# Two graph layers on eight cores: scores of two heads at a time, rests of the split on GpSimd, and a second layer whose leaky pass stands in PSUM

## The chip, the cores and the metric

The kernel runs on the 8 cores of one Trainium2 chip. Each core takes one of the eight batches; the cores exchange nothing. The metric is the device time of the slowest core in microseconds; the profile is that of the slowest core of one execution.

## The reference, cut to what matters

`x` is 2048 nodes by 256 features on each core, `adj` a 2048 x 2048 matrix of zeros and ones that all cores share.

```
# layer 0: attention, softmax within each chunk of 256 keys, chunks summed
q, k, v = x @ W.T + b                  # 4 heads of 64
scores = clip(q @ k.T / 8, -10, 10);  scores[adj == 0] = -10
ctx = sum over 8 chunks of softmax(scores[chunk]) @ v[chunk]
y = layernorm(ctx @ Wo.T + bo + x) * gamma + beta
x1 = layernorm(x + y)
# layer 1: graph attention over all 2048 nodes
h = x1 @ W;  s1, s2 = h @ a1, h @ a2
e = leaky_relu(s1[:, None] + s2[None, :], 0.2) + (1 - adj) * -1e9
out = layernorm(x1 + softmax(e) @ h)
```

Nearly f32 accuracy is kept by splitting: an f32 number is written as a 16-bit value ("hi") and a 16-bit rest ("lo"), and a product takes three 16-bit matmuls (hi hi, hi lo, lo hi). Where that is not done, TensorE multiplies in f32, which it does in more passes.

## The kernel before, in words

The kernel writes out every engine's queue by hand: one function per engine (`sync`, `gpsimd`, `scalar`, `vector`, `tensor`) issues its instructions in order, and semaphores count what is done. An engine that waits holds up all that stands behind the wait. The names below are functions inside those queues, with the lines that the profile shows.

**Start.** The four weights are loaded and transposed on TensorE (`weight_T`, L1107), all before the first projection. For each of four blocks of 512 nodes x is transposed and split (`xT`, `xT_rest` L758), and Q, K and V are projected with three matmuls for each product (`split_mm`, L1128). Q and K are evicted by ScalarE (`qk_value`, L566) and VectorE (`qk_rest`, L768) in pieces of 64 partitions: hi and lo of one head stand in the two halves of the 128 partitions. SP swaps the halves of K into a second tensor by DMA (`swap_k`, L343). The adjacency arrives by DMAs from GpSimd's queue (`load_adj`), is transposed on TensorE (`transpose_adj`, L1120) and becomes `limit`, plus or minus the clip bound (`make_limit` on ScalarE, L555), eight parts for each block.

**Attention** (`attend` of every engine) takes query blocks n = 0..3 of 512 queries; in each, 32 steps: 4 heads by 8 chunks of 256 keys (two key tiles of 128). A step is
- `score` (L1172): 4 matmuls of 128 x 512, two for each key tile, with K and with the swapped K against Q; hi and lo stand in the contraction rows, so two matmuls hold all products. S has two buffers.
- `clip` on VectorE (L793): max with the lower bound, min with `limit`, S to `probs`, 128 x 1024.
- `exps` on ScalarE (L578): exp in place.
- the rests of the split probabilities: tile 0 of a chunk on VectorE (`rest`, L800) in chunks 0, 3, 6; tile 1 on GpSimd (L430) in chunks 0, 1, 3, 4, 6, 7. So 9 of 16 key tiles are split; the other 7 stay f32.
- `pv`, three steps behind the scores (LAG = 3): probabilities times V with a column of ones. A split tile is three matmuls for each of four query tiles (L1198 to L1200), an f32 tile one f32 product (L1202).
- `recip` and `scale` on VectorE (L812, L827) divide by the chunk's sum; `accumulate` on GpSimd (L424) adds to `ctxs`.

Between the steps of block n stand those of block n-1 that follow: output projection (`mix_T`, `mix_project`), output bias and residual (`residual_bo`, `residual_beta` on GpSimd), two layer norms, gamma and residual on GpSimd (L287, L293), the transposed x1 (`x1T`), and `make_mask` (L604, ScalarE), which rescales `limit` for layer 1. The place of each is a table from step number to function (`pe_mix`, `dve_mix`, `pool_mix`).

**Layer 1** first makes h for all nodes and a running maximum over 16 key tiles (`run_max`, L916, VectorE), eight steps of which are done ahead for the second block (RUN_AHEAD = 8), the rest two in each step. Then 4 blocks of 8 steps k, each of two key tiles: `leaky` on ScalarE (L643) writes leaky(s1 + s2) to `gprobs` in SBUF, up to eight steps ahead; `shift` on TensorE makes mask (identity times `limit`, L1269) minus row maximum (L1271) in two PSUM banks, 4 matmuls; VectorE adds both (L1020, 128 x 1024); ScalarE takes the exp (L680); GpSimd the rest (L243); `gat_sum` three steps later multiplies with h, 24 matmuls (L1291 to L1293).

Of the kernel before, what the change touches and what calls it, by code (L numbers as in the profile page):

```python
# [21 lines left out]
ALU = mybir.AluOpType  # L22
# [7 lines left out]
P = 128  # L30
WS = 64.0
# [3 lines left out]
def adj_resnorm_kernel(nc, x, adj, Wq, bq, Wk, bk, Wv, bv, Wo, bo, gamma, beta, W1, a1, out):  # L35
# [23 lines left out]
    DVE_REST = (0, 3, 6)  # L59
    POOL_REST = (0, 1, 3, 4, 6, 7)  # L60
    SPLIT_TILES = sorted([KT * j for j in DVE_REST] + [KT * j + 1 for j in POOL_REST])
    OSB = 3
    LAG = 3
# [8 lines left out]
    with ExitStack() as ctx:  # L72
# [3 lines left out]
        def sem(name):  # L76
# [6 lines left out]
        Q = sb("Q", [P, NB, H, BLK], F16)  # L83
        K1 = sb("K1", [P, H, N], F16)
        K2 = sb("K2", [P, H, N], F16)
# [3 lines left out]
        probs = sb("probs", [P, 4, KT, BLK], F32)  # L89
        prest = sb("prest", [P, 8, BLK], F16)  # L90
        g_prest = prest[:, :, :].rearrange("p (k i) c -> p k i c", i=KT)
# [11 lines left out]

        osb = sb("osb", [P, OSB, NT, DH], F32)
        rz = sb("rz", [P, 2, NT], F32)
# [9 lines left out]

        s12 = sb("s12", [P, MT, 2], F32)
# [5 lines left out]
        floor = sb("floor", [P, 2], F32)  # L122
# [9 lines left out]
        k1f = K1[:, :, :].rearrange("p a b -> p (a b)").bitcast(F32)  # L132
        k2f = K2[:, :, :].rearrange("p a b -> p (a b)").bitcast(F32)
        s1row = k1f[:, 0:2 * BLK].rearrange("p (i q) -> p i q", i=2)
        gprobs = [probs[:, i, :, :] for i in range(4)]
        gprobs += [k1f[:, (2 + 2 * i) * BLK:(4 + 2 * i) * BLK].rearrange("p (i c) -> p i c", i=KT) for i in range(3)]
        gprobs += [k2f[:, 4 * BLK:6 * BLK].rearrange("p (i c) -> p i c", i=KT)]
        GP = len(gprobs)
        GR = 4
        run = k2f[:, 0:BLK]  # L140
        ones = k2f[:, BLK:BLK + P]
        onesb = k2f[:, BLK + P:BLK + P + P // 2].bitcast(BF16)
        s1diag = k2f[:, 2 * BLK:3 * BLK].rearrange("p (t c) -> p t c", t=NT)
        mdiag = k2f[:, 3 * BLK:4 * BLK].bitcast(BF16).rearrange("p (i t c) -> p i t c", i=2, t=NT)


        pbf = probs[:, :, :, :].rearrange("p s i c -> p (s i c)").bitcast(BF16).rearrange(
            "p (s i c two) -> p s i c two", s=4, i=KT, two=2)[:, :, :, :, 1]
# [19 lines left out]
        O = ctx.enter_context(nc.psum_tensor("O", [P, 2, BLK], F32))  # L168
        C = ctx.enter_context(nc.psum_tensor("C", [P, 2, BLK], F32))
# [1229 lines left out]
```

## Time and profile before

| | us |
|---|---|
| median of 3 runs (546.26 to 565.26) | 547.82 |
| the profiled execution | 547.32 |
| its span on the slowest core | 545.5 |
| TensorE busy | 484.2 (89%) |
| VectorE busy | 451.6 (83%) |
| ScalarE busy | 362.2 (66%) |
| GpSimd busy | 327.9 (60%) |

Shares are those of the span. Matmuls are pipelined, so busy time of TensorE can count a matmul's way through the array; differences of starts in the timeline give what one costs the next. In the profile PE is TensorE, DVE VectorE, ACT ScalarE, POOL GpSimd.

### The profile page before, as it was taken

To read this page: it belongs to the slowest core of one execution; us is meant where nothing else is said; L and a number is where in the kernel's file an instruction comes from. 1 tells how busy PE (TensorE), PEld (TensorE's weight loads), DVE (VectorE), ACT (ScalarE), POOL (GpSimd) and SP (SyncE) were. 2 spreads that over 40 slices of the span, in tenths; PEclk is the share of its full clock that TensorE was granted. 3 is DMA by queue.
4 is the path that set the end of the run, shared out by engine and by line. 5 is a ranking of instruction groups with operands and counts; after the bars stand their busy time and mean duration, and the time that the engine had idled before them with its cause. 6 is when DMAs were issued, how large, how long until landed. Compare 5 with 4: busy or idle time off the path is not lost.

```text
span 545.5 us, 11939 instructions; the slowest of 8 cores (540.3 to 545.5 us)
## 1 busy us (share of the span) xinstructions
PE 484.2 (89%) x4808; PEld 371.2 (68%) x4808; DVE 451.6 (83%) x810; ACT 362.2 (66%) x449; POOL 327.9 (60%) x356
## 2 busy tenths in 40 slices
PE   4999799999999998999799999988245999999993
PEld 3556477788878876887677886776221777777773
DVE  2588899989999999999989999988888779784623
ACT  3578744885778874779576777455258686969750
POOL 0234574767887968879667879965103455545560
PEclk9999999999999999999799999999565899999998
DMA  6995991000000025004110000020000000100002
GB/s 187 136 159 120 174 154 40 2 1 2 1 3 1 3 78 78 2 2 56 24 49 32 2 1 2 1 79 1 39 0 0 2 1 1 40 0 20 22 1 77
DMA packets 19414, 21.73 MB, mean 40 GB/s; under 512 B 1440, under 2 KB 17824, under 8 KB 19360
## 3 DMA queue, kind: packets, MB, share of 16 engines
q0 software_dynamic: 7488, 8.39, 11.2%
q1 hardware_dynamic: 11872, 12.59, 8.4%
q8 instruction: 38, 0.62, 0.5%
q14 instruction: 16, 0.13, 0.1%
HBM read 23.07 MB, written 2.10 MB: 46 GB/s over the span
## 4 chain that ended last, share of the span: by engine, by line
PE 53%; DVE 26%; issue 8%; ACT 7%; DMA 4%; POOL 2%; SPq 1%; POOLq 0%; ACTq 0%; DVEq 0%
PE S L1172 10%; DVE probs L793 9%; PE O L1202 9%; PE S L1292 5%; PE S L1291 5%; PE S L1293 5%; PE S L1128 4%; DVE prest L800 3%; PE O L1269 3%; PE O L1271 3%; DVE osb L827 3%; DMA K<-K 2%; ACT Q L566 2%; ACT probs L578 2%; PE C L1128 2%
## 5 line engine op out<-in xcount | busy, mean ns | idle before, releaser
L578 ACT ACTIVATE probs<-probs,lift 128x1024 f32<-128x1024 f32 x128 | 146.6, 1147 | 92.4 <-DVE probs L793 91.3
L793 DVE SCALAR_TENSOR_TENSOR probs<-S,limit 128x1024 f32<-128x1024 f32 x128 | 155.4, 1215 | 8.2 <-PE S L1172 7.7
L430 POOL TENSOR_TENSOR prest<-probs 128x512 f16<-128x512 f32 x96 | 104.7, 1091 | 59.3 <-ACT probs L578 59.1
L1172 PE MATMUL S<-Q,K 128*128 128x512 f16 x512 | 132.1, 381 | 3.5 <-DVE probs L793 2.2
L1202 PEld LDWEIGHTS O<-V,probs 128*128 128x128 f32 x896 | 124.0, 192 | 14.8 <-POOL prest L430 4.0
L1202 PE MATMUL O<-V,probs 128*128 128x65 f32 x896 | 127.2, 276 | 1.9 <-POOL prest L430 1.1
L424 POOL TENSOR_TENSOR ctxs<-ctxs,osb 128x256 f32<-128x256 f32 x112 | 89.6, 800 | 7.7 <-DVE osb L827 5.1
L1198 PE MATMUL O<-V,probs 128*128 128x65 f16 x576 | 77.7, 194 | 6.5 <-DVE osb L827 5.3
L1199 PE MATMUL O<-V,probs 128*128 128x64 f16 x576 | 78.1, 195 | 0.0
L1200 PE MATMUL O<-V,prest 128*128 128x65 f16 x576 | 77.2, 193 | 0.0
L1198 PEld LDWEIGHTS O<-V,probs 128*128 128x128 bf16 x576 | 65.4, 117 | 14.0 <-DVE prest L800 4.4
L1293 PE MATMUL S<-V,prest 128*128 128x257 f16 x256 | 70.2, 274 | 0.0
L1172 PEld LDWEIGHTS S<-Q,K 128*128 128x128 f16 x512 | 44.7, 99 | 37.1 <-DVE probs L793 3.0
L243 POOL TENSOR_TENSOR prest<-probs 128x1024 f16<-128x1024 f32 x16 | 30.3, 1893 | 54.1 <-ACT probs L680 54.1
L1199 PEld LDWEIGHTS O<-V,probs 128*128 128x128 bf16 x576 | 54.5, 98 | 4.7
L800 DVE TENSOR_TENSOR prest<-probs 128x512 f16<-128x512 f32 x48 | 55.0, 1146 | 1.8 <-ACT probs L578 1.8
L1200 PEld LDWEIGHTS O<-V,prest 128*128 128x128 f16 x576 | 54.8, 99 | 0.0
L827 DVE TENSOR_TENSOR osb<-O,rz 128x256 f32<-128x256 f32 x112 | 47.5, 424 | 3.8
L243 POOL TENSOR_TENSOR prest<-K 128x1024 f16<-128x1024 f32 x16 | 30.3, 1893 | 26.0 <-ACT K L680 26.0
L1292 PE MATMUL S<-V,probs 128*128 128x256 f16 x128 | 35.9, 281 | 0.0
L604 ACT ACTIVATE limit<-limit,floor 128x1024 bf16<-128x1024 bf16 x32 | 35.9, 1135 | 0.0
L1291 PE MATMUL S<-V,probs 128*128 128x257 f16 x128 | 35.7, 279 | 0.0
(154 smaller groups left out, 909.7 us busy)
## 6 DMA issues: line engine op xcount, KB each, us to landing
limit<-adj POOLq DMA_DIRECT2D x12, 512.0 KB, 17.5
xin<-x SPq DMA_DIRECT2D x5, 512.0 KB, 4.5
K<-K SPq DMA_DIRECT2D x8, 256.0 KB, 6.2
Q<-x1t SPq DMA_DIRECT2D x4, 512.0 KB, 3.2
out<-x1t SPq DMA_DIRECT2D x3, 512.0 KB, 3.0
probs<-x SPq DMA_DIRECT2D x2, 512.0 KB, 12.1
Q<-adj POOLq DMA_DIRECT2D x4, 256.0 KB, 6.3
x1t<-x SPq DMA_DIRECT2D x1, 512.0 KB, 9.8
```

What stands on the lines that cost most here:

```text
L424: pool.tensor_tensor(dst, dst, osb[:, t % OSB, :, :], ALU.add).then_inc(summed, 1)
L430: pool.tensor_tensor(prest[:, rest_slot(s, 1), :], probs[:, s % 4, 1, :], pbf[:, s % 4, 1, :], ALU.subtract).then_inc(pool_rest_made, 1)
L578: act.activation(probs[:, s % 4, :, :], probs[:, s % 4, :, :], ACT.Exp, scale=1.0 / SC, bias=lift[:, 0:1]).then_inc(exped, 1)
L793: dve.scalar_tensor_tensor(probs[:, s % 4, :, :], S[:, s % 2, :, :], -CLIP, limit[:, j * KT:(j + 1) * KT, blk(n)], ALU.max, ALU.min).then_ ...
L800: dve.tensor_tensor(prest[:, rest_slot(s, 0), :], probs[:, s % 4, 0, :], pbf[:, s % 4, 0, :], ALU.subtract).then_inc(rest_made, 1)
L827: dve.tensor_tensor(dst, o_step(t)[0], rz[:, t % 2, :].unsqueeze(2).to_broadcast([P, NT, DH]), ALU.mult).then_inc(o_scaled, 1)
L1172: last = pe.matmul(S[:, s % 2, i, :], lhsT=K[:, h, m * P:(m + 1) * P], rhs=Q[:, n, h, :], start=r == 0, stop=r == 1)
L1198: pe.matmul(o, lhsT=hi, rhs=Vp[:, m, 0, h, :], start=i == 0, stop=False)
L1199: pe.matmul(o[:, 0:DH], lhsT=hi, rhs=Vp[:, m, 1, h, 0:DH], start=False, stop=False)
L1200: last = pe.matmul(o, lhsT=rest, rhs=Vp[:, m, 0, h, :], start=False, stop=i == KT - 1)
L1202: last = pe.matmul(o, lhsT=probs[:, s % 4, i, cols], rhs=V[:, m, h * DV:(h + 1) * DV], start=i == 0, stop=i == KT - 1)
L1293: last = pe.matmul(acc[:, 0:F + 1], lhsT=lo, rhs=Vg[:, m, 0, 0:F + 1], start=False, stop=end)
```

## The change

Six parts are made together.

1. **Scores of two heads at a time.** Q and K are kept as hi and lo tensors, 128 partitions holding two heads of 64. A step is one key tile of 128 for two heads: three passes (hi hi, lo hi, hi lo) of two matmuls, the first on partitions 0 to 63, the second on 64 to 127, each to its own PSUM bank. The swapped K and its DMAs go. Evictions of Q and K have 128 rows, two for each where there were four. There are still 32 steps in a block, now run in 16 slots of two steps; one clip and one exp (128 x 1024) a step stay.
2. **Rests on GpSimd.** 11 of 16 tiles are split (0, 2, 3, 4, 6, 8, 10, 11, 12, 13, 14), all their rests (128 x 1024, both heads) on GpSimd, two slots ahead of `pv`. One `recip`, `scale` and `accumulate` serve two heads (128 x 512). Probabilities have 6 buffers, the value sums three PSUM banks in turn. Gamma moves from GpSimd to VectorE.
3. **Output bias on TensorE**: a seventh matmul of each projection, ones times a row with bo in two parts; `residual_bo` goes.
4. **Order of the start**: transposes of Wv and Wo behind the first projection, four of the eight adjacency parts and the last V projection inside attention. Work that follows block n is spread so that layer norm 1 and `x1T` of block n-1 fall in block n+1; projections share one PSUM bank.
5. **No mask rescaling**: `run_max` takes min(limit, s2), the add takes min(limit, 0). `make_mask` goes.
6. **Leaky in PSUM**: `leaky` writes to the bank, TensorE adds minus the maximum there (one matmul a tile in place of two), VectorE adds the mask from SBUF in two halves. RUN_AHEAD is 2. `shift`, the adds and `gat_sum` are cut in halves that alternate.

The diff, cut to its core:

```diff
-    DVE_REST = (0, 3, 6)
-    POOL_REST = (0, 1, 3, 4, 6, 7)
-    LAG = 3
+    SPLIT_TILES = (0, 2, 3, 4, 6, 8, 10, 11, 12, 13, 14)
+    LAG = 2
+    SLOTS = 6
...
-        RUN_AHEAD = 8
+        RUN_AHEAD = 2
...
-            RUN_AT[k], left = left[:2], left[2:]
+            RUN_AT[k], left = left[:2 + (k < 4)], left[2 + (k < 4):]
...
@@ gpsimd @@
-                pool.tensor_tensor(prest[:, rest_slot(s, 1), :], probs[:, s % 4, 1, :], pbf[:, s % 4, 1, :],
-                                   ALU.subtract).then_inc(pool_rest_made, 1)
+            def rest(t):
+                if tile(t) in SPLIT_TILES:
+                    pool.wait_ge(exped, t + 1)
+                    pool.tensor_tensor(prest[:, t % SLOTS, :, :], probs[:, t % SLOTS, :, :], pbf[:, t % SLOTS, :, :],
+                                       ALU.subtract).then_inc(pool_rest_made, 1)
...
+                for u in range(SLOT):
+                    p = n * SLOT + u
+                    if p > 0:
+                        rest(2 * p - 1)
+                    if not first and u in pool_first:
+                        pool_first[u](n - 1)
+                    if p > LAG:
+                        accumulate(p - LAG - 1)
...
+                    rest(2 * p)
...
             for n in range(1, NB - 1):
                 load_adj(n)
+            split_v(2)
...
@@ scalar @@
-                if k >= GP:
-                    wait_used(act, k - GP)
...
+                if k > 0:
+                    act.wait_ge(g_added, 2 * (k - 1) + i + 1)
...
+                act.activation(O[:, i, :], s1row[:, n % 2, :], ACT.Prelu, bias=s12[:, m, 1:2], alpha=SLOPE).then_inc(g_leaky, 1)
...
                     if k + 1 < NB * CH:
-                        leaky(k + 1)
-                    act.wait_ge(g_added, k + 1)
+                        leaky(k + 1, 0)
+                    act.wait_ge(g_added, 2 * k + 2)
                     act.activation(gprobs[k % GP], gprobs[k % GP], ACT.Exp, scale=1.0 / GS, bias=g_lift[:, 0:1]).then_inc(g_exped, 1)
+                    if k + 1 < NB * CH:
+                        leaky(k + 1, 1)
...
@@ vector @@
+                    if p > LAG:
+                        recip(p - LAG - 1)
+                        scale(p - LAG - 1)
...
+                    clip(n, 2 * u)
...
+                    clip(n, 2 * u + 1)
...
+            def g_add(k, i):
+                n, j = divmod(k, CH)
+                dve.wait_ge(g_shift, 2 * k + i + 1)
+                dve.scalar_tensor_tensor(gprobs[k % GP][:, i, :], limit[:, j * KT + i, blk(n)], 0.0, O[:, i, :],
+                                         ALU.min, ALU.add).then_inc(g_added, 1)
...
@@ tensor @@
-                for i in range(KT):
-                    m = j * KT + i
-                    for r, K in enumerate((K1, K2)):
-                        last = pe.matmul(S[:, s % 2, i, :], lhsT=K[:, h, m * P:(m + 1) * P], rhs=Q[:, n, h, :],
-                                         start=r == 0, stop=r == 1)
+                passes = ((0, 0), (1, 0), (0, 1))
+                for kk, qk in passes:
+                    for e in range(2):
+                        rows_e = slice(e * DH, (e + 1) * DH)
+                        last = pe.matmul(S[:, t % 2, e, :], lhsT=K[rows_e, kk, o, m * P:(m + 1) * P],
+                                         rhs=Q[rows_e, n, qk * FT + o, :],
+                                         start=(kk, qk) == passes[0], stop=(kk, qk) == passes[-1])
...
+                for u in range(SLOT):
+                    p = n * SLOT + u
+                    score(n, 2 * u, no_wait=p == 0)
...
+                    score(n, 2 * u + 1, no_wait=p == 0)
...
+                    if p >= LAG:
+                        pv(2 * (p - LAG))
+                        pv(2 * (p - LAG) + 1)
...
+                if t == 2 and n < NB - 1:
+                    pe.wait_ge(mix_read, n * 2 + 1)
...
-                if k < NB * CH:
-                    shift(k)
-                if k >= GLAG:
-                    gat_sum(k - GLAG)
+                for h in range(2):
+                    if k < NB * CH:
+                        shift(k, h)
+                    if k >= GLAG:
+                        gat_sum(k - GLAG, h)
```

## Rows read from the trace of the kernel before

**Rows 1.** By stretch: length, busy us of PE, PEld, DVE, ACT, POOL; clock; DMA.
```profile
58.70:129.60 70.90, 66.95 (x792) 51.94 (x789) 67.72 (x111) 45.23 (x42) 45.59 (x52) 1.00 0.39 64
129.60:202.00 72.40, 71.66 (x868) 58.34 (x867) 67.72 (x128) 56.06 (x57) 60.97 (x64) 1.00 0.03 8
202.00:287.60 85.60, 79.86 (x919) 64.07 (x916) 80.74 (x135) 59.70 (x61) 64.19 (x73) 0.96 0.24 45
287.60:367.70 80.10, 76.24 (x889) 60.49 (x886) 76.05 (x140) 51.88 (x53) 65.96 (x70) 1.00 0.05 15
367.70:412.40 44.70, 23.79 (x150) 16.73 (x146) 37.56 (x84) 20.95 (x53) 8.73 (x13) 0.73 0.03 12
412.40:536.00 123.60, 119.53 (x901) 89.25 (x902) 82.14 (x148) 90.76 (x134) 64.25 (x38) 0.95 0.04 14
```

**Rows 2.** Groups by line and shape, attention: xcount | busy us, mean ns | idle before.
```profile
L793 DVE SCALAR_TENSOR_TENSOR probs<-S,limit 128x1024 f32<-128x1024 f32 x128 | 155.4, 1215 | 8.2 <-PE S L1172 7.7
L578 ACT ACTIVATE probs<-probs,lift 128x1024 f32<-128x1024 f32 x128 | 146.6, 1147 | 92.4 <-DVE probs L793 91.3
L1172 PE MATMUL S<-Q,K 128*128 128x512 f16 x512 | 132.1, 381 | 3.5 <-DVE probs L793 2.2 <-DMA K<-K 0.7
L800 DVE TENSOR_TENSOR prest<-probs 128x512 f16<-128x512 f32 x48 | 55.0, 1146 | 1.8 <-ACT probs L578 1.8
L827 DVE TENSOR_TENSOR osb<-O,rz 128x256 f32<-128x256 f32 x112 | 47.5, 424 | 3.8
```

**Rows 3.** Timeline in block 2: the longest VectorE rest, and GpSimd beside it.
```profile
257.18 4.72 DVE L800 TENSOR_TENSOR prest<-probs 128x512 f16<-128x512 f32 x1 [0.88 <-ACT probs L578]
...
259.09 1.26 POOL L293 TENSOR_TENSOR r<-r,xin 128x512 f32<-128x512 f32 x1
```

**Rows 4.** Timeline of TensorE in attention, block 2: start us, us, instruction.
```profile
237.97 1.90 PE L1202 MATMUL O<-V,probs 128*128 128x65 f32 x16
239.71 1.03 PE L1172 MATMUL S<-Q,K 128*128 128x512 f16 x4
...
240.57 0.19 PE L1198 MATMUL O<-V,probs 128*128 128x65 f16 x1
...
241.30 1.02 PE L1172 MATMUL S<-Q,K 128*128 128x512 f16 x4
242.16 0.33 PE L1202 MATMUL O<-V,probs 128*128 128x65 f32 x2
...
243.45 0.61 PE L1120 MATMUL C<-identb,WTh 128*128 128x128 bf16 x8
```

**Rows 5.** The start: timeline of TensorE, and the group of VectorE's evictions of Q.
```profile
6.46 2.18 PE L1107 MATMUL S<-ident,Q 128*128 128x128 f32 x8
...
12.47 1.11 PE L1107 MATMUL S<-ident,Q 128*128 128x128 f32 x4 [0.44 <-DMA Q<-L_gnn_Wo]
...
24.78 0.59 PE L1128 MATMUL S<-xTh,WTh 128*128 128x512 f16 x2 [1.31 <-DVE xTl L758]
...
34.77 0.59 PE L1128 MATMUL S<-xTh,WTh 128*128 128x512 f16 x2 [1.16 <-DVE xTl L758]
...
L768 DVE SCALAR_TENSOR_TENSOR Q<-S,bqk,Q 64x512 f16<-64x512 f32 x16 | 12.0, 750 | 10.0 <-ACT Q L566 9.8
```

**Rows 6.** Layer 1: two rows of TensorE's timeline, then groups by line and shape.
```profile
442.56 0.27 PE L1291 MATMUL S<-V,K 128*128 128x257 f16 x1
...
445.21 0.59 PE L1269 MATMUL O<-limit,identb 128*128 128x512 bf16 x2
...
L243 POOL TENSOR_TENSOR prest<-K 128x1024 f16<-128x1024 f32 x16 | 30.3, 1893 | 26.0 <-ACT K L680 26.0
L293 POOL TENSOR_TENSOR r<-r,xin 128x512 f32<-128x512 f32 x6 | 7.7, 1276 | 0.0
L643 ACT ACTIVATE K<-K,s 128x512 f32<-128x512 f32 x32 | 21.1, 706 | 0.0
L916 DVE SCALAR_TENSOR_TENSOR C<-limit,s,C 128x512 f32<-128x512 bf16 x42 | 31.6, 753 | 0.9
```

More of the change, by code:

```diff
@@ L509, in split_v @@
                 last.then_inc(v_split, 1)
-            for n in range(0, NB - 1):
-                split_v(n)
+            split_v(0)
+            split_v(1)
             pool.wait_ge(x_in[NB - 1], 16)
@@ L690, in _ @@
             xT_value(0)
-            for i in range(4):
-                weight_value(i)
+            weight_value(0)
+            weight_value(1)
             act.wait_ge(bias_made, 1)
@@ new lines, in y_last_residual, with mix_stats2 @@
+            def y_last_residual(g):
+                dve.wait_ge(ln_rstd[0], g + 1)
+                dve.wait_ge(res_made, (g + 1) * 2)
+                for t in range(NT):
+                    dve.wait_ge(y_mult, NB - 1 + t + 1)
+                    dve.scalar_tensor_tensor(r1[:, t, :], r1[:, t, :], rs[:, 1, t:t + 1], x1t[:, t, :],
+                                             ALU.mult, ALU.add).then_inc(y_last, 1)
+            def mix_stats2(g, *tiles):
+                for t in tiles:
+                    if g < NB - 1:
+                        dve.wait_ge(y_made, g * 2 + t // 2 + 1 + AHEAD)
+                    else:
+                        dve.wait_ge(y_last, t + 1)
+                    stats(1, t)
@@ L1159, in v, with score @@
                 last.then_inc(v_psum, 1)
-            def score(n, s, head=False):
+            def score(n, s, no_wait=False):
                 t = n * STEPS + s
-                h, j = s // CH, s % CH
-                if isinstance(n, int) and h == 0 and j * KT % NT == 0:
-                    pe.wait_ge(k_swapped, (j * KT // NT + 1) * 32 + AHEAD)
-                if not head:
+                m, o = tile(t), t % STEPS // MT
+                if n == 0 and o == 0 and m % NT == 0:
+                    pe.wait_ge(k_split, m // NT + 1 + AHEAD)
+                if not no_wait:
@@ L1259, in shift @@
-            def shift(k):
+                    if p >= LAG:
+                        pv(2 * (p - LAG))
+                        pv(2 * (p - LAG) + 1)
+                    if n > 1 and u in (1, 2):
+                        x1T(n - 2, u - 1)
+                    if not first and u in pe_mix:
+                        pe_mix[u](n - 1)
+                    if n < NB - 1 and u in adj:
+                        transpose_adj(n + 1, adj.index(u))
+                    if u == 12:
+                        mix_T(n, 0)
@@ L1262, in shift, with prime @@
+            def prime():
+                for i in range(KT):
+                    last = pe.matmul(O[:, i, :], lhsT=identb[:, :], rhs=limit[:, 0, blk(0)], start=True, stop=True)
+                last.then_inc(g_primed, 1)
+            def shift(k, i):
                 n, j = divmod(k, CH)
-                if j == 0:
+                if j == 0 and i == 0:
                     pe.wait_ge(mdiag_made, n + 1)
-                    pe.wait_ge(mask_made, (n + 1) * CH)
-                if k >= 1:
-                    pe.wait_ge(g_added, k)
@@ L1268, in shift @@
[L1268 to L1275 removed]
+                pe.wait_ge(g_leaky, 2 * k + i + 1)
+                pe.matmul(O[:, i, :], lhsT=onesb, rhs=mdiag[:, n % 2, :, :].rearrange("p t c -> p (t c)"),
+                          start=False, stop=True, skip_group_check=True).then_inc(g_shift, 1)
```

756 lines of the change are left out of this document (394 added, 362 removed).

## The prediction

> **What bounds the kernel now.** I read the table of busy time by stretch first [rows 1]. Attention of layer 0 runs from the first score matmul at 58.71 us to the last value matmul at 367.7, in four query blocks of 70.9, 72.4, 85.6 and 80.1 us: 309 us of the span of 545.5. In block 1 (129.6 to 202) TensorE is busy 71.66 of 72.40 us, VectorE 67.72, GpSimd 60.97: TensorE sets the pace and VectorE is just behind. Blocks 2 and 3 do the same work in 13 and 8 us more; there VectorE is busy 80.74 and 76.05 us, more than TensorE needs for the work of a block. The list of groups says why: the 48 VectorE rests (L800) take 1146 ns on average for 128x512, while the timeline has one that took 4.72 us, from 257.18 on, while GpSimd ran one SBUF operation after another [rows 2, 3]. The clip (L793), twice the size and read from PSUM, takes 1215 ns on average. So VectorE loses time in the rests, and I read part of the extra 13 and 8 us as theirs.
>
> The timeline of TensorE gives the price of a step's parts by differences of starts [rows 4]: four score matmuls 0.86 us (239.71 to 240.57), so 0.216 each; a value step of two split tiles 0.73 (240.57 to 241.30); of two whole f32 tiles 1.74 (237.97 to 239.71); of one of each 1.29 (242.16 to 243.45).
>
> Before attention, each block of x takes 10.0 us (24.78 to 34.77), and what each waits for at its start is xTl on VectorE, which stands behind four 64-row evictions of 750 ns [rows 5]. Layer 1 runs from 412.4 to 536 with TensorE at 119.5 of 123.6 [rows 1]; a step is 2.65 us of value matmuls (442.56 to 445.21) and 4 x 0.216 of shift, 3.5 in all [rows 4, 6].
>
> **The change, part by part.** The sum is made against the profiled execution: 547.32 us, of which the span is 545.5; the runs shown have a median of 547.82, so the two stand for each other.
>
> *Start.* The transposes of Wv and Wo go behind the first projection, which now waits for Wo's transposes at 12.47; Wq's and Wk's are done at 8.64 [rows 5]; I take 3.5 us of the 3.8 between (at least 0). The eight 64-row evictions of a block on each of ScalarE and VectorE become four of 128 rows. By the price of 128x512 between 424 ns for 256 columns and 1215 for 1024 [rows 2], 1.03 ns a column, an eviction is 0.69 us, so 3.0 us become 1.4 ahead of xTl. Then TensorE is the limit: 24 matmuls of 0.216, 24 of 0.11 (2.65 / 24), some 0.9 of transposes, 8.7 us. Three blocks gain 1.3 each, 4 us. The last block keeps four of its eight adjacency parts and leaves its V projection to attention: 4.5 us earlier, of which 4.4 (24 x 0.11 and four parts) come back as TensorE work in block 0. The K swaps go; all scores together waited 0.7 us for them [rows 2], so this is worth nothing by itself. First score at about 46.7 (58.7 - 3.5 - 4 - 4.5): minus 12.
>
> *Attention, TensorE.* A step keeps its size (1024 score columns, exp 1147 ns, clip 1215), but holds one key tile of two heads. Before: 4 matmuls, 0.864 us. After: 3 passes of 2 matmuls with 64 contraction rows, the two on separate halves of the partitions and in separate PSUM banks. No row shows such a pair. If both share the array at one time a step is 3 x 0.216 = 0.648, if not, 6 x 0.216 = 1.296. I take 0.648, because nothing that the two read or write is common, and keep 1.296 as a rival. That is 6.9 us less in a block of 32 steps. Eleven tiles of 16 are split, not nine: per head and block 3 x 0.73 + 3 x 1.29 + 2 x 1.74 = 9.54 us become 3 x 0.73 + 5 x 1.29 = 8.64, times four heads 3.6 us. The bias matmuls cost 4 x 0.11. TensorE: block 1 from 72 to 62.
>
> *Attention, VectorE.* Twelve rests a block go (13.8 us in block 1 at 1146 ns); 32 scales of 424 ns become 16 of 0.69, gaining 2.5; layer-norm gains one 128x1024 product with gamma (1.2) and small shifts. VectorE falls from 67.7 to about 53 a block. Also gone are the long rests of blocks 2 and 3.
>
> *Attention, GpSimd* takes this over. 22 rests of 128x1024 a block at 1893 ns (the same form as L243 [rows 6]) are 41.6 us, 14 sums of 128x512 at 1.28 (L293) 17.9, residuals 4 x 1.28 and the layer norm's roots, some 2.5: 67 us, and in block 2 the issues of eight DMAs, some 3 us. It reads only what ScalarE finished at least half a slot before; the values of a pair are due two slots later, some 3 us after the last rest is normally made, so backlogs of 3 us are hidden and only the mean counts. GpSimd is then the longest of the three (67 against 62 and 53). With 3 us a block for the uneven slots (projections fall in two, where TensorE has 1.3 + 2 x 1.29 + 14 x 0.11 = 5.4 us) I take 67 for block 0 (no mix, but V and four adjacency parts), 70, 73 and 70, plus 2 for the last two pairs: 282 against 309, minus 27. Bounds: 263 if only TensorE counted (65, 62, 62 and 60, with the same 3 a block and 2); 300 if the backlog showed in each of the 24 slots that hold two rests, where GpSimd has 2 x 1.89 + 1.28 = 5.06 us for a slot of 4.3.
>
> *Moved and added waits.* GpSimd's split of V for block 2 now stands behind eight adjacency DMA issues; those values are first due in slot 6 of attention, some 20 us later, so the slots ahead hide it. SP loads each residual a block early, where nothing behind it is due soon. The second pair of projections waits for VectorE's read of the first, since both share a bank; the next scores are queued behind it on TensorE. The read stands ahead of the slot's clips and is over some 1.5 us into the slot, the projections come at 3.9; without that cover it would cost 0.7 us in each of three blocks.
>
> *Between the layers* (44.7 us, VectorE busy 37.6 of it [rows 1]). Six running-max steps of 753 ns (L916) move into the loop and the last split of h behind the row maximum; the layer norm of the last block drops a normalising step. The half mask goes from ScalarE, which is not on this chain. The added two pairs at the end wait for norm and transposes of block 2. I take minus 3 (0 to minus 7).
>
> *Layer 1.* Two of four shift matmuls go: 0.43 us of 3.5 a step, at most 13.8 us in 32 steps. But leaky now writes the bank that the add must first empty. One half's circle is leaky 0.71 (L643), a shift that lasts 0.38 (as L1172's 381 ns), an add of 0.69, the exp of 1.15 which stands ahead of the next leaky on ScalarE, and hand-overs: 3.1 us. VectorE has two adds of 0.69 for one of some 1.2, and two or three running-max steps of 0.753: 2.9 to 3.6 us a step for 21 steps; row maximum and layer norm, for which each step had 3.5 - 1.2 - 2 x 0.753 = 0.8 us of slack, now stand in the circle. Queued behind a late add are exp, the next leaky and with it TensorE, whose value matmuls stand behind the shift in order. I take 0: two slow blocks pay for two quicker ones. Bounds minus 12 and plus 13.
>
> Sum: 547.3 - 12 - 27 - 3 + 0 = 505.
>
> **Rivals.** *Change of mode*: TensorE goes from 64-row to 128-row work and back in each of 64 slots. A 65-column matmul lasts 0.19 us while its followers start 0.03 apart (24 in 0.73) [rows 4]; if the array must run empty, 128 times 0.16 us are 20 us. GpSimd's lead hides a few: 505 + 17 = 522. For it: every slot has both kinds. Against: nothing in the trace shows a change of mode.
>
> The Trainium skill's "TensorEngine Tiling (Array Packing)", Key Properties, speaks for it: a change of tiling mode, not merely of tile, drains TensorE. No run here shows the price.
>
> *The circle in layer 1* decides: 3.9 us a step for 3.5, plus 13: 518. For it: the three durations that make 3.1 us leave no slack for the extra work. Against: extra work falls in five steps of eight at most.
>
> *The pairs do not overlap* (the other side). A step costs 1.296 us: 32 x 0.432 - 3.6 = 10.2 us more TensorE in a block, 81 to 83 us where TensorE is the limit, some 331 us for attention: 505 + 50 = 555, slower than before. It decides from 0.11 us on top of 0.216 a pass, where 6 passes in 64 slots eat the 42 us that TensorE gains. For it: the trace has no two matmuls at one time. Against: disjoint rows and banks.
>
> The Trainium skill, "TensorE: Matmul & The Clock Gate", Part 3 (packing small matmuls), speaks against this rival: it has matmuls on different row groups running at one time. No row here shows a pair of them.
>
> **Chances.** Forecast 0.57, mode 0.17, circle 0.13, no overlap 0.10, the remaining 0.03 a stall I do not see. The forecast's own range is 488 to 521 (attention's bounds, 486 to 523, little cut); the range to hold 8 in 10 reaches over mode and circle: 488 to 532. About 2% (11 us) can be told from no change: faster below 537, slower above 559. Faster 0.85 (the first three, less a joint miss), same 0.07 and slower 0.08, which share the pairs that do not overlap and the unseen stall.
>
> **What would show it.** Right: two score matmuls with nearly one start, steps of about 0.65 us; first score near 47; slots of 4.2 to 4.5 us with GpSimd busy over 90%; no VectorE operation of several us; steps of 3.1 to 3.7 in layer 1. Wrong: score starts 0.216 apart throughout; a gap at each change between scores and values; TensorE waiting for rests; TensorE waiting for leaky in most steps of layer 1.

## The result, and the profile after

The kernel after the change takes 516.46 us (median of 4 runs, 515.31 to 518.13), the kernel before beside it 547.82: a ratio of 0.944, 95% interval 0.940 to 0.948. That is 31 us less, where 42 had been forecast. Some executions run several per cent longer, the cores of a die at a lower clock than the others; times and ratios here leave them out (of the four of the kernel before, one of 565.26 us). The profiled execution took 517.14 us; its slowest core (core 4) has a span of 515.4. Cut at the places of the prediction's sum, except for the start of layer 1:

| stretch of the slowest core | before | forecast | after |
|---|---|---|---|
| up to the first score matmul | 58.7 | 46.7 | 51.1 |
| attention, to the last value matmul | 309.1 | 282 | 293.5 |
| from there to layer 1's first shift matmul | 41.0 | 38 | 41.6 |
| from there to layer 1's last value matmul | 128.4 | 128.4 | 120.5 |
| rest | 8.3 | 8.3 | 8.7 |

So 4.4 us of the start and 11.5 of attention are missing. The other misses depend on the cut. By the first shift matmul (408.82 us before), 3.6 us are missing between the layers, and layer 1 gave 7.9 that were not forecast. The cut of [rows 1], 412.4, is VectorE's first add, L1020 in the kernel before:

```profile
407.00 5.51 DVE L916 SCALAR_TENSOR_TENSOR C<-limit,s,C 128x512 f32<-128x512 bf16 x7
412.42 1.22 DVE L1020 TENSOR_TENSOR probs<-probs,O 128x1024 f32<-128x1024 f32 x1
```

In the kernel after, the first add (L1079) starts at 386.76. By this cut the time between the layers went from 44.6 to 42.2 us, minus 2.4 where 3 had been forecast, and layer 1 from 124.8 to 119.9, minus 4.9 where nothing had been.

The busy time by stretch of the kernel after, with attention cut at the first score of each block and of the last slot (329.4), answers to [rows 1]:

```profile
51.10:125.30 74.20, 68.46 (x917) 50.34 (x918) 62.70 (x76) 49.73 (x47) 57.33 (x43) 0.95 0.36 56
125.30:193.00 67.70, 67.70 (x983) 51.16 (x982) 58.41 (x92) 47.10 (x47) 65.21 (x44) 1.00 0.09 18
193.00:264.10 71.10, 68.90 (x992) 51.82 (x992) 59.60 (x96) 50.45 (x53) 70.43 (x52) 1.00 0.20 39
264.10:329.40 65.30, 62.64 (x867) 46.57 (x868) 56.06 (x91) 41.37 (x44) 62.78 (x42) 1.00 0.06 18
329.40:344.60 15.20, 11.01 (x154) 9.54 (x151) 5.98 (x13) 5.79 (x8) 12.15 (x10) 0.73 0.09 36
344.60:386.10 41.50, 23.63 (x148) 16.93 (x146) 33.27 (x83) 13.36 (x45) 6.97 (x10) 0.75 0.03 13
386.10:506.60 120.50, 109.29 (x850) 82.62 (x850) 90.26 (x198) 89.48 (x134) 64.24 (x38) 0.95 0.04 14
```

Block 1 is TensorE's: 67.70 of 67.70 us busy, GpSimd 65.21. Block 2 is GpSimd's: 70.43 of 71.10. The forecast had 67, 70, 73 and 70 us and 2 at the end. Blocks 1 to 3 came out at 67.7, 71.1 and 69.5 (65.3 and a last slot of 4.2), 4.7 us better. Block 0 is 7.2 worse, and the end of attention 11.0 instead of 2. That attention's shortfall sits in these two places is what the experiments start from.

The groups that answer to [rows 2] and the long rest of [rows 3]:

```profile
L449 POOL TENSOR_TENSOR prest<-probs 128x1024 f16<-128x1024 f32 x88 | 168.8, 1930 | 17.1 <-ACT probs L600 16.8
L1257 PE MATMUL S<-Q,K 64*128 64x512 f16 x768 | 96.0, 382 | 3.8 <-DVE probs L815 3.8
```

768 score matmuls keep TensorE busy for 96.0 us, where 512 took 132.1. The 88 rests take 1.93 us each on GpSimd, near the 1893 ns that priced them. A slot's work on TensorE shows in its timeline by differences of starts, here one slot with mixed value steps and one with two split tiles:

```profile
308.89 1.47 PE L1257 MATMUL S<-Q,K 64*128 64x512 f16 x12
310.29 0.20 PE L1284 MATMUL R<-V,probs 128*128 128x65 f16 x1
...
313.12 1.47 PE L1257 MATMUL S<-Q,K 64*128 64x512 f16 x12
314.52 0.20 PE L1284 MATMUL R<-V,probs 128*128 128x65 f16 x1
...
316.09 1.47 PE L1257 MATMUL S<-Q,K 64*128 64x512 f16 x12
```

Two score steps take 1.40 us to the first value matmul (1.296 by the forecast), two mixed value steps 2.83 (2.58), two of split tiles 1.57 (1.46): slots of 4.23 and 2.97. Seven of the first fifteen slots of block 3 have one of these lengths; the others carry more work or wait, 3.43 to 5.77 us. Each change from scores to values or back costs 0.1 us: twelve score matmuls at 0.216 a pair need 1.296, 48 value matmuls 0.03 apart 1.46 (0.73 for 24 in [rows 4]).

At the start, TensorE's timeline shows the gained time waiting for a load:

```profile
9.68 0.60 PE L1212 MATMUL S<-xTh,WTh 128*128 128x512 f16 x2 [1.08 <-DVE WTl L755]
...
17.59 1.97 PE L1222 MATMUL R<-ident,x1t 128*128 128x128 f32 x8 [3.80 <-DMA x1t<-x]
```

```profile
15.40:22.20 6.80, 4.61 (x15) 2.77 (x16) 2.37 (x3) 1.02 (x1) 3.21 (x4) 0.50 0.82 197
```

The first projection starts at 9.68 us instead of 13.37. But the transposes of x's block 1, at 17.23 before, start at 17.59: they wait 3.80 us for the load. While TensorE stood idle the granted clock fell to 0.50, the lower of its two levels (1.2 and 2.4 GHz), and the next block of x starts 11.0 us later, at 28.58. The block from there on takes 8.7 us, as forecast.

In block 0, slots 8 to 11 take 4.9, 6.1, 9.5 and 5.0 us. VectorE's timeline there, and GpSimd's:

```profile
84.54 2.00 DVE L883 SCALAR_TENSOR_TENSOR s1diag<-rows,s1diag 128x256 f16<-128x256 f32 x1
...
89.87 2.07 DVE L891 SCALAR_TENSOR_TENSOR rows<-s1diag,ident,rows 128x256 f16<-128x256 f16 x1
...
94.97 4.81 DVE L763 TENSOR_TENSOR xin<-x1t,cTl 128x256 f32<-128x256 f32 x4
```

```profile
84.30 1.95 POOL L449 TENSOR_TENSOR prest<-probs 128x1024 f16<-128x1024 f32 x1
...
89.77 1.89 POOL L449 TENSOR_TENSOR prest<-probs 128x1024 f16<-128x1024 f32 x1 [1.03 <-ACT probs L600]
...
95.18 3.99 POOL L449 TENSOR_TENSOR prest<-probs 128x1024 f16<-128x1024 f32 x2 [1.04 <-ACT probs L600]
```

Three small preparations, products of layer 1's weights among them, last as long as the GpSimd rests beside them; of the four products two took 0.41 us and two 2.1. The clips and with them the scores are queued behind. From 86 to 101 us TensorE is idle for 5.3, and then its granted clock falls to the lower level:

```profile
86.00:101.00 15.00, 9.73 (x134) 7.08 (x130) 14.86 (x18) 6.57 (x6) 8.98 (x7) 0.99 0.00 1
...
100.80:107.50 6.70, 6.70 (x52) 4.58 (x51) 5.81 (x8) 3.92 (x4) 3.06 (x2) 0.50 0.29 76
```

On core 3 the lower level held for half as long (100.4 to 103.8), and block 0 took 72.7 us there, 1.5 less. So some 3 us of block 0's 74.2 are the clock's, an estimate from these two cores.

The end of attention on GpSimd:

```profile
331.00 3.73 POOL L449 TENSOR_TENSOR prest<-probs 128x1024 f16<-128x1024 f32 x2
334.71 0.22 POOL L432 TENSOR_SCALAR rs<-mv 128x4 f32<-128x4 f32 x1
335.01 1.04 POOL L434 TENSOR_TENSOR rs<-rs,mhalf 128x4 f32<-128x4 f32 x1
336.03 1.26 POOL L443 TENSOR_TENSOR ctxs<-ctxs,osb 128x512 f32<-128x512 f32 x1
337.25 1.89 POOL L449 TENSOR_TENSOR prest<-probs 128x1024 f16<-128x1024 f32 x1
```

There is no gap: GpSimd is late with everything. TensorE's last scores are over at 330.7, the last rest at 339.14, and the last pair of value steps starts at 339.24. It takes 5.3 us instead of 2.83, at the lower level of the clock (0.73 on the mean of this stretch), after TensorE had stood idle for 4.2 us of the 15.2. On core 3, whose clock was back at the upper level by then, it takes 2.9.

### The profile page after: what moved, and what is told of

Same layout as the page of the kernel before. It is cut to its first block, busy times and chain, and to the rows that moved or that the text cites. A ratio compares the mean times of both kernels' runs of the same rounds, so it can differ in the third digit from the quotient of the medians.

```text
span 515.4 us, 12187 instructions; the slowest of 8 cores (509.4 to 515.4 us)
## 1 busy us (share of the span) xinstructions
PE 452.3 (88%) x5146; PEld 335.0 (65%) x5146; DVE 391.8 (76%) x695; ACT 318.3 (62%) x403; POOL 356.5 (69%) x284
## 4 chain that ended last, share of the span: by engine, by line
PE 44%; POOL 21%; DVE 15%; issue 8%; ACT 7%; DMA 2%; SPq 1%; POOLq 0%; ACTq 0%; DVEq 0%
POOL prest L449 11%; PE R L1288 8%; PE S L1257 8%; PE S L1212 5%; POOL ctxs L443 5%; DVE probs L815 3%; PE S L1401 3%; PE S L1400 3%; PE S L1402 3%; DVE R L978 3%; DMA x1t<-x 2%; PE R L1212 2%; DVE probs L1079 2%; PE R L1284 2%; ACT R L667 2%
## 5 line engine op out<-in xcount | busy, mean ns | idle before, releaser
L449 POOL TENSOR_TENSOR prest<-probs 128x1024 f16<-128x1024 f32 x88 | 168.8, 1930 | 17.1 <-ACT probs L600 16.8
L1288 PE MATMUL R<-V,probs 128*128 128x65 f32 x640 | 115.7, 293 | 0.0
L1284 PE MATMUL R<-V,probs 128*128 128x65 f16 x704 | 101.0, 195 | 9.2 <-DVE osb L838 5.1
L1284 PEld LDWEIGHTS R<-V,probs 128*128 128x128 bf16 x704 | 82.6, 121 | 36.9 <-issue 25.5
L1285 PE MATMUL R<-V,probs 128*128 128x64 f16 x704 | 101.0, 196 | 0.0
L1286 PE MATMUL R<-V,prest 128*128 128x65 f16 x704 | 99.6, 193 | 0.0
L1257 PE MATMUL S<-Q,K 64*128 64x512 f16 x768 | 96.0, 382 | 3.8 <-DVE probs L815 3.8
L1288 PEld LDWEIGHTS R<-V,probs 128*128 128x128 f32 x640 | 98.7, 195 | 0.0
L244 POOL TENSOR_TENSOR prest<-probs 128x1024 f16<-128x1024 f32 x24 | 45.4, 1893 | 58.6 <-ACT probs L703 58.6
L443 POOL TENSOR_TENSOR ctxs<-ctxs,osb 128x512 f32<-128x512 f32 x56 | 71.2, 1271 | 8.2 <-DVE osb L838 7.8
L1286 PEld LDWEIGHTS R<-V,prest 128*128 128x128 f16 x704 | 67.6, 100 | 0.0
L1285 PEld LDWEIGHTS R<-V,probs 128*128 128x128 bf16 x704 | 67.2, 99 | 0.0
L1079 DVE SCALAR_TENSOR_TENSOR probs<-limit,R 128x512 f32<-128x512 bf16 x48 | 32.9, 685 | 17.1 <-PE R L1379 16.4
L978 DVE SCALAR_TENSOR_TENSOR R<-limit,s,R 128x512 f32<-128x512 bf16 x56 | 42.1, 751 | 1.3
```

The costliest lines, as they stand in the source:

```text
L443: pool.tensor_tensor(dst, dst, osb[:, p % OSB, :, :], ALU.add).then_inc(summed, 1)
L449: pool.tensor_tensor(prest[:, t % SLOTS, :, :], probs[:, t % SLOTS, :, :], pbf[:, t % SLOTS, :, :], ALU.subtract).then_inc(pool_rest_made, 1)
L1257: last = pe.matmul(S[:, t % 2, e, :], lhsT=K[rows_e, kk, o, m * P:(m + 1) * P], rhs=Q[rows_e, n, qk * FT + o, :], start=(kk, qk) == passes ...
L1284: pe.matmul(o, lhsT=hi, rhs=Vp[:, m, 0, h, :], start=i == 0, stop=False)
L1285: pe.matmul(o[:, 0:DH], lhsT=hi, rhs=Vp[:, m, 1, h, 0:DH], start=False, stop=False)
L1286: last = pe.matmul(o, lhsT=rest, rhs=Vp[:, m, 0, h, :], start=False, stop=i == KT - 1)
```

## The experiments

All are edits of the kernel after; each is told with its ratio to the kernel before, where the kernel after has 0.944.

**Do the pairs run at one time?** First the order of the passes:

```diff
-                for kk, qk in passes:
-                    for e in range(2):
+                for e in range(2):
+                    for kk, qk in passes:
```

> The three passes of a score step are issued head by head, not pass by pass, so that only the last pass of head 0 and the first of head 1 are neighbours on separate halves of the rows. Theory (the pairs run at one time): a step's matmuls start over 5 to 6 passes of 0.216, 1.08 to 1.30 us instead of 0.65; 128 steps, 55 to 83 us more where TensorE sets the pace; block 1 goes from 67.7 to 82 to 88 us and the kernel to 570 to 600 us. Rival (GpSimd sets the pace, as the prediction held, and TensorE has room): only what goes past GpSimd's 65 us in a block counts, some 20 us less. Rival (the near equal starts are only how the records are made): nothing changes, 516 us.

516.28 us, ratio 0.942 (0.938 to 0.945): no change. Block 1 by its row:

```profile
122.40:190.20 67.80, 67.80 (x984) 51.69 (x980) 58.39 (x91) 47.13 (x47) 65.18 (x44) 1.00 0.09 18
```

The theory's number fell, but this does not tell why six matmuls fit into 0.65 us. The second run does, with both heads on the same rows:

```diff
-                        rows_e = slice(e * DH, (e + 1) * DH)
+                        rows_e = slice(0, DH)
```

> Both score matmuls of a pass read rows 0 to 63 (head 1 then gets the scores of head 0, so the output is not the reference's); nothing else is changed. The order of the passes made no difference before, so the starts alone do not tell why six matmuls of 512 columns fit into 0.65 us. Theory (two matmuls run at one time because they stand on separate halves of the rows): a step takes 6 x 0.216 = 1.30 us, 0.65 more in each of 128 steps, 83 us where TensorE sets the pace; block 1 goes from 67.7 to 85 to 89 us, the kernel to 580 to 600. Rival (a matmul with 64 rows simply takes half the time): nothing changes, 516 us, steps of 0.65.

One execution, 602.67 us, with an output that is not the reference's. On its slowest core block 0 took 110.7 us at a granted clock of 0.76; the others ended between 571 and 581. Block 1 of one of these:

```profile
133.20:221.60 88.40, 88.40 (x984) 59.96 (x980) 60.78 (x91) 47.67 (x46) 68.34 (x47) 1.00 0.07 14
```

88.4 - 67.7 = 20.7 us, 0.647 in each of 32 steps: on the same rows a step takes twice as long. Separate halves of the rows do run at one time, and in whichever order they are issued.

**What does a change between 64 and 128 rows cost?** An extra matmul of 8 columns between the two value steps of each slot of blocks 1 to 3, once with 64 rows, once with 128:

```diff
                         pv(2 * (p - LAG))
+                        if not first:
+                            pe.matmul(R[:, bank(2 * (p - LAG)), BLK - 8:BLK], lhsT=K[0:64, 0, 0, 0:P],
+                                      rhs=Q[0:64, n, 0, 0:8], start=True, stop=True)
                         pv(2 * (p - LAG) + 1)
```

> Between the two value steps of each slot of blocks 1 to 3 stands one extra matmul with 64 contraction rows and 8 columns; its result is not used. Theory (a change between 64-row and 128-row work costs TensorE 0.10 us each way, by the two gaps seen in a slot): the value steps stand 0.2 us further apart than with the same matmul on 128 rows, 48 x 0.2 = 9.6 us more than that kernel, 6 to 10 where GpSimd sets some slots; 523 to 527 us. Rival (the 0.10 us is the step's wait for its semaphores, not the change of rows): the extra matmul costs the same on 64 and 128 rows, 0.03 us, and both stay at 516 to 518.

> The same extra matmul of 8 columns, on 128 rows; its result is not used. Theory (change of rows costs): without a change it costs 0.02 to 0.03 us, 1 to 2 us in all, 516 to 518 us. Rival (it is not the change of rows): the same time as with 64 rows.

64 rows: 521.43 us, ratio 0.951 (0.947 to 0.954). 128 rows: 516.36, ratio 0.940 (0.935 to 0.944). Block 1 with 64 and with 128 rows:

```profile
124.10:195.30 71.20, 71.20 (x1001) 53.38 (x999) 59.05 (x92) 47.81 (x47) 66.35 (x45) 1.00 0.08 17
```

```profile
127.30:195.40 68.10, 68.10 (x1001) 51.54 (x1000) 58.50 (x92) 47.22 (x47) 65.34 (x44) 1.00 0.09 18
```

3.1 us in 16 slots, 0.19 for two changes. It is the change of rows and not a wait. In all of attention the difference is 4.8 us and not 9.6: 1.9 in block 2 and 1.4 in block 3, where TensorE has idle time, and the end is 1.6 shorter. The Trainium skill, "TensorEngine Tiling (Array Packing)", Key Properties, says that changing the tiling mode drains TensorE; these runs agree in that a change costs time, 0.10 us.

**Why is block 0 late?** The products go to GpSimd and the bias rows' four operations ahead of attention:

```diff
-            dve_w1 = {9: w1_products, 10: w1_columns, 14: w1_rest}
+            dve_w1 = {10: w1_columns, 14: w1_rest}
...
+            pool.wait_ge(w1_in, 3 * 16)
+            for t in range(FT):
+                for i in range(2):
+                    last = pool.tensor_tensor(wtmp[:, i, t, :], w1f[:, t, 0:F], abc[:, i, :], ALU.mult)
...
```

> The four products for layer 1's columns go to GpSimd ahead of attention, and the four small operations that make the bias rows go ahead of attention on VectorE, while GpSimd issues DMAs. Theory (in block 0 these SBUF operations stood still on VectorE for as long as a GpSimd rest ran, 8 us too long in sum, with the clips behind them): each takes its usual 0.3 to 0.9 us, VectorE's slots 8 to 11 of block 0 go from 6.1, 9.5 and 5.0 us to 4.2 to 4.7, block 0 from 74.2 to 67 to 69 us and the kernel to 509 to 512. Rival (block 0 is late for another reason, its adjacency parts and limits): block 0 stays at 72 to 74 us, the kernel at 515 to 517.

510.88 us, ratio 0.932 (0.929 to 0.935). Block 0 takes 65.1 us on all cores, 9.1 less, and the clock stays at 1.00 in it. Yet the kernel gains only 5.6. The rows of block 3 say why: core 4, ten microseconds of it, and core 0:

```profile
252.70:322.70 70.00, 67.34 (x868) 49.64 (x866) 56.04 (x90) 41.51 (x44) 62.76 (x42) 0.93 0.05 17
...
259.00:269.00 10.00, 10.00 (x66) 6.90 (x62) 5.03 (x7) 4.65 (x7) 9.09 (x6) 0.50 0.14 54
...
249.90:315.10 65.20, 62.54 (x867) 46.53 (x868) 55.94 (x90) 41.28 (x44) 62.72 (x42) 1.00 0.06 18
```

On cores 3 and 4 the granted clock stood at 0.50, the lower level, for 10 us, just after TensorE had stood idle for 2 us at the start of the block, and the block took 4.8 us more. Core 0 was idle as long there and kept its clock; why only two cores lost it stays open.

**Is it GpSimd's running beside it that stretches a VectorE operation?** Six rests of a block go back to VectorE:

```diff
+    DVE_RESTS = (3, 11, 13)
...
+                    if p > 0 and tile(t) in DVE_RESTS:
+                        dve.wait_ge(exped, t + 1)
+                        dve.tensor_tensor(prest[:, t % SLOTS, :, :], probs[:, t % SLOTS, :, :], pbf[:, t % SLOTS, :, :],
+                                          ALU.subtract).then_inc(dve_rest_made, 1)
...
```

> Six of the 22 rests of a block (tiles 3, 11 and 13 of both head pairs) go from GpSimd back to VectorE, between the slot's two clips. Theory (an SBUF operation of VectorE stands still while GpSimd runs one): a rest that takes 1.2 us by itself takes 1.9 us and more on the mean, VectorE goes from 58.4 to over 70 us in block 1, blocks 1 to 3 do not get shorter, 515 to 525 us. Rival (the long operations of block 0 had another cause): 1.2 us each, VectorE at 66 us in block 1, GpSimd at 54 instead of 65, block 2 falls from 71.1 to 68 us and the kernel to 511 to 513.

526.25 us, ratio 0.961 (0.957 to 0.965). The line of these rests (durations: least, median, most in ns), and block 1:

```profile
L953 DVE TENSOR_TENSOR prest<-probs x24: 1212/1397/5455, 61.1 to 345.5; 128x1024 f16<-128x1024 f32 x24
```

```profile
123.10:200.20 77.10, 70.60 (x980) 52.49 (x980) 72.40 (x100) 47.67 (x47) 59.33 (x42) 0.96 0.07 15
```

Alone it takes 1.21 us (five of the 24 have no GpSimd operation beside them, all at 1.21 to 1.22), on the mean 1.81, once 5.46; VectorE goes from 58.4 to 72.4 us, block 1 from 67.7 to 77.1. The clips, which read PSUM and SBUF, keep their 1.21 us throughout. The Trainium skill, "SBUF — State Buffer", Who interferes with whom, has it that a VectorE instruction with two SBUF inputs contends with a GpSimd instruction that reads SBUF, for ports that are an exclusive lock. The trace agrees. The one of 5.46 us (188.64 to 194.10) started beside a rest and had two more GpSimd operations and the start of a fourth beside it, so it waited past more than one.

**What ends attention?** Two edits of GpSimd's order. The root ahead of the rests in the last slot of a block:

```diff
+                    if not first and u == 15:
+                        rstd(1, n - 1)
                     if p > 0:
                         rest(2 * p - 1)
-                    if not first and u in pool_first:
+                    if not first and u in pool_first and u != 15:
```

> In the last slot of a block GpSimd makes the second layer norm's root before the slot's first rest, not after two rests. Theory (at the start of blocks 2 and 3 VectorE waits for that root, 3.0 us in block 2, with the clips and so the scores queued behind it): the two first slots of block 2 lose 2.2 us over the usual and those of block 3 1.5; both go, 513 us (minus 3 to 4), the end of attention within 1.3 us either way. Rival (GpSimd's sum of work sets blocks 2 and 3, 70.4 of 71.1 us busy): the root's place changes nothing, 516 us, and TensorE waits for rests instead.

511.13 us, ratio 0.932 (0.927 to 0.936). The gain came, but not where the theory had it. Blocks 2 and 3 (without the last slot) and the end:

```profile
191.80:262.70 70.90, 68.64 (x991) 51.89 (x992) 59.76 (x96) 50.85 (x53) 70.40 (x52) 1.00 0.20 39
262.70:327.30 64.60, 62.26 (x865) 46.57 (x864) 56.10 (x90) 41.33 (x44) 62.56 (x41) 1.00 0.06 18
327.30:340.60 13.30, 9.40 (x155) 8.31 (x155) 6.14 (x13) 6.01 (x8) 12.36 (x10) 0.87 0.10 41
```

Block 2 is as long as before: VectorE's wait for the root falls from 3.0 to 1.2 us, TensorE waits 2.3 us ahead of the value matmuls instead, and GpSimd is busy for all but 0.5 us, as the rival said. The end is 1.9 us shorter at a clock of 0.87 instead of 0.73, and the time between the layers 41.6 becomes 40.6. The gain at the end is the clock's: the last rest is made 8.4 us after the last scores in both kernels. Core 3 of the kernel after has the same clock at the end, and with it 12.9 us from its last slot on, where the other cores have 14.6 to 15.4:

```profile
326.43:339.32 12.89, 9.40 (x155) 7.92 (x155) 6.14 (x13) 5.95 (x8) 12.32 (x10) 0.87 0.11 41
```

The other edit, rests first:

```diff
                     if p > 0:
                         rest(2 * p - 1)
+                    if ends:
+                        rest(2 * p)
...
-                if v % 2 == 1:
-                    x1T(NB - 2, v // 2 % 2)
+            for h in range(2):
+                x1T(NB - 2, h)
...
```

> In the last two slots of attention GpSimd makes the rests ahead of the sums and the root, and TensorE makes the two transposes for layer 1 behind both of the last value steps. Theory (the end waits for GpSimd's backlog: the last rest was made 8.4 us after the last scores): the last pair can start 3.2 to 3.8 us earlier, and ends 4 to 6 us earlier where TensorE's clock stays up; 510 to 513 us. Rival (what follows needs the sums and the norm of block 2, which now come later): the time goes back between the layers, 41.6 us become 45 to 47, 515 to 517.

517.60 us, ratio 0.944 (0.941 to 0.947): the rival. Attention is 2 us shorter, the time between the layers 46.1 instead of 41.6. VectorE's timeline shows what came late:

```profile
339.42 0.69 DVE L842 TENSOR_TENSOR osb<-R,rz 128x512 f32<-128x512 f32 x1 [2.54 <-POOL ctxs L443]
```

With the sums behind the rests, the scaling waits for a buffer, the last value step for the scaling, and the norm and its transposes come after that. So the backlog does not go away by this order: the work is done later in another place.

**Is the start a matter of the loads' order?**

```diff
+            load_x(1)
             load_w(2)
             load_w(3)
             load_row(0, bv_in)
-            for n in range(1, NB):
+            for n in range(2, NB):
...
```

> The load of x's block 1 goes ahead of the loads of Wv and Wo, and its transposes ahead of those weights' transposes, on every engine. Theory (the first projection starts 3.7 us earlier than in the kernel before, but TensorE then waits 3.8 us for x's block 1, which lands at 17.5 us behind five other loads): it lands 3 to 4 us earlier, the transposes of Wv and Wo come just behind, first score at 47 to 49 instead of 51.1 us; 512 to 514 us. Rival (all loads together set the time; Wv and Wo now land at 16 to 17 and the projection of V waits): first score stays at 50 to 51, 516 us.

517.42 us, ratio 0.944 (0.940 to 0.947): the rival. x's block 1 now lands at 10.2 to 12.4 us and nothing waits for it, but the first scores start at 47.1 to 50.1 us on the eight cores (median 48.3), where they start at 45.9 to 51.1 (median 46.9) without the edit. On the slowest core x's block 0 itself landed at 7.0 us (4.6 on core 4 of the kernel after).

**Does the running maximum cost ahead of layer 1's loop, and in it?**

```diff
-        RUN_AHEAD = 2
+        RUN_AHEAD = 8
```

> Eight running-max steps of layer 1's second block instead of two are made ahead of its loop, as in the kernel before. Theory (a step of the loop past 3.09 us is VectorE's, and VectorE is on the chain between the layers): the loop falls from 120.5 to 116 to 118 us, the time between the layers rises by the 6 x 0.75 us; 516 to 518 us. Rival (VectorE's work is hidden between the layers): only the loop changes, 512 to 514. Rival (the slow steps come from the row maximum and the norm alone): only the time between changes, 519 to 521.

515.61 us, ratio 0.939 (0.937 to 0.942), not to be told from the kernel after. On core 1 of each the time to the first shift is the same 41.5 us, and from there on layer 1 takes 119.7 instead of 120.5. But the steps stand behind this cut and ahead of VectorE's first add, here in this run and then in the kernel after:

```profile
377.96 5.51 DVE L978 SCALAR_TENSOR_TENSOR R<-limit,s,R 128x512 f32<-128x512 bf16 x7
383.38 0.68 DVE L1079 SCALAR_TENSOR_TENSOR probs<-limit,R 128x512 f32<-128x512 bf16 x1
```

```profile
382.40 0.76 DVE L978 SCALAR_TENSOR_TENSOR R<-limit,s,R 128x512 f32<-128x512 bf16 x1
385.23 0.69 DVE L1079 SCALAR_TENSOR_TENSOR probs<-limit,R 128x512 f32<-128x512 bf16 x1 [2.07 <-PE R L1379]
```

The first add comes 44.7 us after attention with eight steps ahead and 42.1 with two, and from it on layer 1 takes 116.5 and 119.9 us. So the theory holds: the six steps cost 2.6 us ahead of the loop, where 2.07 of their 4.5 were idle time of VectorE, and 3.4 in it. The two sides nearly cancel.

**The two edits that gained, together** (the products and bias rows, and the root):

> The two edits that gained, in one kernel: layer 1's products on GpSimd and the bias rows made ahead of attention, and the root ahead of the rests in a block's last slot. Theory (they act in separate places and add): block 0 at 65.1 us, blocks 2 and 3 at 70.9 and 64.7, the end of attention 13.3, between the layers 40.6; 516.5 - 9.1 - 3.6 = 504 us (502 to 506). Rival (with the products moved, the granted clock fell to 0.65 for some 10 us at the start of block 3 on two of eight cores, which cost these 4.8 us, and the slowest core sets the time): it falls here as well, 508 to 511. If the wait for the root was what let the clock fall, it does not.

506.40 us (median of 5 runs), ratio 0.922 (0.919 to 0.925). The slowest core by stretch, as above:

```profile
48.96:115.70 66.74, 64.93 (x920) 48.30 (x920) 52.99 (x68) 49.91 (x47) 59.45 (x47) 1.00 0.38 62
...
183.40:255.80 72.40, 70.14 (x990) 53.36 (x992) 59.73 (x96) 50.75 (x53) 70.42 (x52) 0.98 0.21 38
...
320.50:333.60 13.10, 9.20 (x155) 8.20 (x154) 6.20 (x14) 5.84 (x8) 12.23 (x10) 0.87 0.10 41
```

42 us below the kernel before, the gain that had been forecast for the change alone. Block 3 keeps its clock on all eight cores; block 2 lost 1.5 us to the clock (0.98) on seven. On the slowest core block 0 took 66.7 us where the others took 65.1: GpSimd's products waited 7.7 us for their load there, and VectorE 2.4 us for the split of V behind them. The 504 of the sum had neither.

## Why the prediction came out as it did

516 us lies inside the range of 488 to 532; the sum was 11 us too low, with errors of both signs. On the slowest core 22 us were lost against it (the start 4.4, block 0 7.2, the end of attention 9.0, and 1 in small terms), and 10 came back that the sum did not hold (blocks 1 to 3 4.7, layer 1 4.9). That the sum missed by 11 and not by twice as much is luck.

- *Start, minus 12; it was minus 7.6.* The step that failed is "I take 3.5 us" for the transposes of Wv and Wo: the first projection does start 3.7 us earlier, but what is late next is x's block 1, and on the slowest core the clock that fell in that wait took 2.3 us more (11.0 for 8.7). The block lands between 12.5 and 18.6 us on the eight cores, which start their scores between 45.9 and 51.1 (median 46.9, before 57.4 by the same count). The middle core gained 10.5 us, and the slowest core is one with late loads. At the upper level of the clock the 8.7 us of a block were right.
- *Attention on TensorE, 72 to 62 us in block 1; it was 67.7.* The pairs overlap as taken, 0.648 a step; the price of no overlap, 1.296 us a step, was right, as the run on the same rows shows; its block of 88.4 us, put at 81 to 83, is longer by the sizes that follow. These two were off: 32 changes of rows a block, 3.1 us, counted at nothing in the sum, and mixed value steps of 1.37 instead of 1.29 per head, 1.6 us a block (310.29 to 311.66, from the same timeline); 1 us of the 5.7 stays over. The first was the rival "change of mode", which had 0.16 us for a change that costs 0.10. So this rival was no other way the change could go but a part of it.
- *GpSimd, 67 us a block.* 65.2 in block 1 and 70.4 in block 2: the size was right, and blocks 1 to 3 came out 4.7 us better than taken. That GpSimd "is then the longest of the three" holds in block 2 alone; in block 1 TensorE is, with 67.7. What failed is "backlogs of 3 us are hidden and only the mean counts", and with it "plus 2 for the last two pairs". The backlog is hidden while there is a next slot; at the end of attention it all shows, 11 us instead of 2. From the last scores on it is 8.4 us to the last rest, which is the backlog, and 5.3 for the last pair at the lower level of the clock, which takes 2.9 on core 3.
- *VectorE, "Also gone are the long rests".* The rests are gone, their cause is not: small SBUF operations left on VectorE in block 0 waited for GpSimd, whose share had grown. Block 0 took 74.2 us instead of 67, and moving them gave 9.1 back, some 3 of it the clock's by the estimate above. The sign that was to show the step right, no VectorE operation of several us, was too coarse: four operations of 0.4 to 0.5 us took 2.0 to 2.1. The prediction had the mechanism in its first part and did not ask which other operations it would meet. It also read long rests into block 3: of the 48 only three took over 2 us (3.36, 2.11 and 4.72), all in block 2, and none in block 3 took over 1.3.
- *Between the layers, minus 3; it was minus 2.4,* by the cut of the prediction at VectorE's first add. The six running-max steps that moved are the gain: with them ahead again, 2.6 us come back. By the cut at the first shift the same kernel shows plus 0.6, as these steps stand behind the first shift. What else sets this stretch was not tried beyond the root's place, which gave 1 us.
- *Layer 1, 0; it was minus 4.9.* The step that failed is "two slow blocks pay for two quicker ones": no block is slower by more than 0.3 us. The two in the middle have steps of 3.09 us instead of 3.52, and in each block one of 5.16, in which the transposes of the running maximum wait for VectorE's last step of it; from the starts of the first shifts, eight steps take 28.9 and 29.9 us where they took 29.6. The first block gains 2.0 from the first add on (27.2 for 29.3) and the last, which has no maximum to make, 2.4 (33.9 for 36.3). The steps that moved into the loop cost it 3.4 us. The circle did not decide: TensorE waited 9.2 us for leaky in all. A step without extra work, and the slow one's cause:

```profile
414.00 0.38 PE L1379 MATMUL R<-mdiag,K 128*128 128x512 bf16 x1
...
417.09 0.38 PE L1379 MATMUL R<-mdiag,K 128*128 128x512 bf16 x1
...
431.76 0.66 PE L1413 MATMUL R<-ident,K 128*128 128x128 f32 x4 [1.00 <-DVE K L981]
```

## What to carry to other kernels

When work moves to GpSimd, list every VectorE operation with two SBUF inputs that stays beside it and price each at the length of what GpSimd runs; a few small ones on the path cost 9 us here, with the clock that fell in the gaps they made. A backlog that the steady state hides is paid at the end of the pipeline, 8.4 us here, with the clock on top, so the end needs its own sum. An early start is worth what the next load allows, on the core whose loads come last. And where work moves across a cut between two stretches, cut before and after at the same event, or a gain shows up in the wrong one.

## What the runs showed of the hardware that was not expected

- Score matmuls issued head by head take as long as those issued in turns (block 1 67.8 and 67.7 us). In the trace the second of two neighbours starts 10 ns behind the first instead of 3, and pairs follow each other after 0.216 us in both. Started strictly in order, the two steps of a slot would need nine passes of 0.216, as only three times in twelve two neighbours stand on separate rows; they take six. So TensorE took up matmuls on the other half ahead of two issued earlier. The Trainium skill, "TensorE: Matmul & The Clock Gate", Part 3, has matmuls start and end strictly in order; here the measurement decides against it.
- The same 2 us of idle TensorE at the start of block 3 cost two of eight cores 4.8 us by a clock of 0.50 over ten microseconds, and the others nothing. With eight running-max steps ahead it was one core, the slowest of that run. As the slowest core is the time, an idle stretch that looks harmless on six cores sets it on the other two.
